# Single-head attentions re-cut into a pipeline over units on 128 partitions, in an eight-stage transformer

**Trace summary.** How to read it: one execution, slowest core, us unless ns; L and a number is a source line. 1 busy time by engine, 2 the same in 40 slices (tenths; PEclk the granted TensorE clock), 3 DMA queues, 4 the chain that set the end, 5 groups by cost and what they waited for, 6 DMA issues and landing times.

```text
span 2758.4 us, 60318 instructions
## 1 busy us (share of the span) xinstructions
PE 2474.5 (90%) x25408; PEld 1684.8 (61%) x25408; DVE 1849.8 (67%) x2647; ACT 1680.8 (61%) x2104; POOL 1083.1 (39%) x642
## 2 busy tenths in 40 slices
PE   5999899969778997668999999999999999999986
PEld 3998767756555565435566666656566566656553
DVE  6899411245774443367887878888887888788862
ACT  3566434423332112347888888888888888888873
POOL 1000000010000000047766767666766767666750
PEclk9999999977888997679999999999999999999998
DMA  4000200002000000000000000100100000000000
GB/s 136 2 2 2 65 6 1 1 1 71 1 2 1 1 1 0 1 16 2 2 2 34 9 2 1 34 9 2 34 9 2 2 34 9 2 2 2 2 5 12
DMA packets 36107, 35.98 MB, mean 13 GB/s; under 512 B 8420, under 2 KB 31612, under 8 KB 34940
## 3 DMA queue, kind: packets, MB, share of 16 engines
q1 hardware_dynamic: 35112, 32.03, 3.8%
q10 hardware_dynamic: 728, 0.11, 0.0%
HBM read 31.08 MB, written 1.05 MB: 12 GB/s over the span
## 4 chain that ended last, share of the span: by engine, by line
POOL 29%; issue 25%; PE 1%; POOLq 0%; ACT 0%; DVE 0%
POOL lt_rotated L1494 15%; POOL lt_scaled L1500 7%; POOL lt_p L1518 6%; POOL lt_xs L1510 1%; PE lt_psC L1415 1%; PE lt_psC L1423 0%; POOLq L1499 0%; PE lt_psC L1387 0%; ACT lt_gl L1569 0%; DVE lt_hT L1678 0%; POOLq L1493 0%; POOLq L1283 0%; PE lt_psD L1376 0%; PE lt_psC L1432 0%; DVE x_rows L1739 0%
## 5 line engine op out<-in xcount | busy, mean ns | idle before, releaser
L1500 POOL TENSOR_TENSOR lt_scaled<-lt_rotated,lt_norms 128x1024 f32<-128x1024 f32 x192 | 371.6, 1956 | 336.6 <-ACT lt_norms L1563 336.6
L1494 POOL TENSOR_TENSOR lt_rotated<-lt_straight,lt_crossed 128x1024 f32<-128x1024 f32 x192 | 451.4, 2372 | 31.1 <-DVE lt_crossed L1662 31.1
L145 POOL TENSOR_TENSOR ln_rstd<-ln_var,minus_half_sb 128x4 f32<-128x4 f32 x32 | 34.3, 1072 | 969.9 <-DVE ln_var L139 969.9
L1518 POOL TENSOR_TENSOR lt_p<-lt_p,lt_rsum 128x1024 f32<-128x1024 f32 x96 | 182.8, 1904 | 112.6 <-DVE lt_rsum L1719 112.6
L1668 DVE TENSOR_REDUCE lt_norm_sums<-lt_squares 128x32 f32<-128x2048 f32 x96 | 218.5, 2276 | 0.0
L1989 DVE SCALAR_TENSOR_TENSOR x_rows<-psY,route_weights,x_rows 128x128 f32<-128x128 f32 x256 | 72.0, 344 | 193.8 <-PE psY L1924 193.1
L1324 PE MATMUL lt_psA<-bank,lt_xs 128*128 128x512 f32 x384 | 194.5, 630 | 4.3 <-issue 2.4
L1959 ACT ACTIVATE hT<-psH,w_l_b 128x512 f32<-128x512 f32 x160 | 108.8, 687 | 142.6 <-PE psH L1916 139.4
L1705 DVE TENSOR_REDUCE lt_rmax<-lt_psD 128x16 f32<-128x1024 f32 x96 | 117.6, 1225 | 107.3 <-PE lt_psD L697 107.3
L1340 PE MATMUL lt_psD<-bank,lt_xs 128*128 128x512 f32 x384 | 180.7, 593 | 2.6 <-DVE lt_p L1708 2.6
L1324 PE MATMUL lt_psB<-bank,lt_xs 128*128 128x512 f32 x384 | 181.7, 596 | 0.0
(11 more groups left out here) (325 smaller groups left out, 5859.7 us busy)
## 6 DMA issues: line engine op xcount, KB each, us to landing
bank<-in_L_Wqkv SPq DMA_DIRECT2D x6, 1536.0 KB, 8.0
bank<-in_L_Wo SPq DMA_DIRECT2D x6, 512.0 KB, 9.7
bank<-in_L_ffn_w SPq DMA_DIRECT2D x1, 2048.0 KB
lt_w<-in_L_W SPq DMA_DIRECT2D x6, 341.0 KB
w_l_W<-in_L_ffn_W SPq DMA_DIRECT2D x3, 512.0 KB, 6.1
x_rows<-in_x SPq DMA_DIRECT2D x4, 256.0 KB, 4.1
ctxT_sb<-in_ctxT SPq DMA_DIRECT2D x1, 1024.0 KB, 6.1
w_l_w<-in_L_ffn_W SPq DMA_DIRECT2D x2, 512.0 KB
```

The costliest lines, as they stand in the source:

```text
L1494: nc.gpsimd.tensor_tensor(rotated[:, which, :], straight[:, which, :], crossed[:, which, :], ALU.add).then_inc(sig("qk_rotated").sem, 1)
L1500: nc.gpsimd.tensor_tensor(v3(scaled[:, which, :], H), v3(rotated[:, which, :], H), cols(norms[:, which * H:(which + 1) * H]), ALU.mult).th ...
L1518: nc.gpsimd.tensor_tensor(v3(p[:], H), v3(p[:], H), cols(rsum[:]), ALU.mult).then_inc(sig("p_ready").sem, 1)
```

**Old kernel.**

- time, median of 3 runs: 2763.17 us (2760.91 to 2764.19)
- the profiled execution: 2760.18 us, span 2758.4 us
- TensorE matmul busy: 2474.5 us, 90%
- VectorE busy: 1849.8 us, 67%
- ScalarE busy: 1680.8 us, 61%
- GpSimd busy: 1083.1 us, 39%
- mean granted TensorE clock: 0.946

**Reference program.**

```python
# L1: one head, mask, values added to x
w = softmax(q @ k.T / sqrt(128) + mask); out = w @ v          # q from layernorm(x), k and v from ctx
# L3: two ways (x to ctx, ctx to x), each with one head, mixed by a gate
char2sub = softmax(Q_char @ K_sub.T * scale) @ V_sub
sub2char = softmax(Q_sub @ K_char.T * scale) @ V_char
gate = sigmoid(concat([char2sub, sub2char], -1) @ Wg.T + bg)
out = gate * char2sub + (1 - gate) * sub2char
# last stage, six times: attention within windows of 32 tokens under a mask, then the FFN
sim = where(mask, -max, einsum('bhwie,bhwje->bhwij', q, k) * 8.0); attn = softmax(sim)
```

**Patch.**

`narrow_attention` is rewritten as a pipeline over units: scores of unit i, weighted values of unit i - 1 and projections of unit i + 1 in one step. Scores and softmax lie on all 128 partitions (two sequences abreast, 4 tiles of 64 keys); the turn of p is done in 64x64 products. The value projection reads the context directly, without GpSimd's copy. `v` and `oT` have two buffers, and the layernorm is turned in `psT`. The gate is a tanh of half the sum, whose factor and offset are folded into the two operations that mix; GpSimd takes the difference. In the local transformer, the two mask products read 64 rows each, one the upper and one the lower half of `maskT`. Semaphores start from zero, and the increments at the start are gone. The L1 mask is loaded to both halves of the partitions.

```diff
@@ -67,11 +67,11 @@
     def __init__(self, sem):
-        self.sem, self.base = sem, 1
+        self.sem, self.base = sem, 0
...
@@ -327,8 +326,6 @@
             @block.gpsimd
             def _(pool):
-                for n in names[0::2]:
-                    pool.sem_inc(k.signals[n].sem, 1)
...
@@ -341,8 +338,6 @@
             @block.tensor
             def _(pe):
-                for n in names[1::2]:
-                    pe.sem_inc(k.signals[n].sem, 1)
...
@@ -735,237 +730,270 @@
...
+        qT, kT = (sb(n, [P, GRP]) for n in ("qT", "kT"))
+        v = [sb(f"v{parity}", [P, GRP]) for parity in range(2)]
+        p, pT = (sb(n, [P, TPG, S]) for n in ("p", "pT"))
+        rmax, rsum = (sb(n, [P, TPG]) for n in ("rmax", "rsum"))
...
+        psS = k.ps(ctx, k.name("na_psS"), [P, TPG, S])
+        psT = k.ps(ctx, k.name("na_psT"), [P, GRP])
         psO = k.ps(ctx, k.name("na_psO"), [P, 2, GRP])
         psG = k.ps(ctx, k.name("na_psG"), [P, GRP])
         if mix:
...
+            oT = [sb(f"oT{parity}", [P, 2, GRP]) for parity in range(2)]
+            gate, diff, half_bias = sb("gate", [P, GRP]), sb("diff", [P, GRP]), sb("half_bias", [P, 1])
+        seqs = lambda t: t[:].unsqueeze(2).to_broadcast([P, TPG, S])
...
+        def gated_group(i):
+            return i // 2 - 1 if mix and i % 2 == 0 and 2 <= i <= U else None
+        def mixed_group(i):
+            return (i - 3) // 2 if mix and i % 2 and 3 <= i <= U + 1 else None
+        def added_group(i):
+            return (i - 4) // 2 if mix and i % 2 == 0 and 4 <= i else None
+        def norm_step(i, after):
+            starts = [-1] + [2 * n + 2 if mix else n for n in range(1, NG)]
+            return starts.index(i - after) if i - after in starts else None
...
         with nc.Block() as block:
             @block.gpsimd
             def _(pool):
...
+                def step(i):
+                    if norm_step(i, 1) is not None:
+                        norm.root(pool, norm_step(i, 1))
+                    g = gated_group(i)
+                    if g is not None:
+                        pool.wait_ge(*sig("o_read").got(2 * g + 2))
+                        pool.wait_ge(*sig("y_ready").got(g))
+                        nc.gpsimd.tensor_tensor(diff[:], oT[g % 2][:, 0, :], oT[g % 2][:, 1, :], ALU.subtract).then_inc(
+                            sig("differed").sem, 1)
+                        pool.wait_ge(*sig("differed").got(g + 1))
...
             def _(pe):
...
+                def step(i):
+                    if is_unit(i):
+                        pe.wait_ge(*sig("kT_ready").got(i + 1))
+                        pe.wait_ge(*sig("p_shifted").got(i))
                         for t in range(TPG):
...
+                            for b in range(SPT):
+                                cols = slice((t * SPT + b) * S, (t * SPT + b + 1) * S)
+                                last = nc.tensor.matmul(psS[b * S:(b + 1) * S, t, :], qT[:, cols], kT[:, cols], start=True,
+                                                        stop=True)
+                        last.then_inc(sig("s_ready").sem, 1)
+                    if is_unit(i - 1):
+                        pe.wait_ge(*sig("pT_ready").got(i))
+                        pe.wait_ge(*sig("v_ready").got(i))
+                        pe.wait_ge(*sig("o_read").got(i - 1))
+                        values = v[(i - 1) % 2]
                         for t in range(TPG):
                             for b in range(SPT):
                                 rows = slice(b * S, b * S + S)
+                                at = slice(t * P, (t + 1) * P)
                                 if mix:
...
+                                    last = nc.tensor.matmul(psO[:, b, t * S:(t + 1) * S], values[rows, at], pT[rows, t, :],
+                                                            start=True, stop=True)
                                 else:
...
+                                    last = nc.tensor.matmul(psO[rows, 0, at], pT[rows, t, :], values[rows, at],
+                                                            start=True, stop=True)
                         last.then_inc(sig("o_ready").sem, 1)
...
+                    if norm_step(i, 2) is not None:
+                        pe.wait_ge(*sig("pT_ready").got(min(i, U)))
+                        norm.turn(pe, norm_step(i, 2), lambda t: psT[:, t * P:(t + 1) * P])
+                    if is_unit(i + 1):
+                        wq, _, wk, _, wv, _, queries, context = ways[(i + 1) % W]
+                        at = (i + 1) // W * GRP
+                        if (i + 1) // W == NG - 1:
+                            norm.kept(pe, 1)
+                        pe.wait_ge(*sig("kT_ready").got(i + 1))
+                        nc.tensor.matmul(psQK[:, 0, :], wq[:], queries[:, at:at + GRP], start=True, stop=True)
+                        nc.tensor.matmul(psQK[:, 1, :], wk[:], context[:, at:at + GRP], start=True, stop=True).then_inc(
+                            sig("k_proj").sem, 1)
+                        pe.wait_ge(*sig("v_ready").got(i + 1))
+                        for t in range(TPG):
+                            last = nc.tensor.matmul(psV[:, t * P:(t + 1) * P], context[:, at + t * P:at + (t + 1) * P], wv[:],
+                                                    start=True, stop=True)
+                        last.then_inc(sig("v_proj").sem, 1)
+                    g = gated_group(i)
+                    if g is not None:
+                        pe.wait_ge(*sig("o_read").got(2 * g + 2))
+                        pe.wait_ge(*sig("x_added").got(g))
                         for half in range(2):
...
+                            last = nc.tensor.matmul(psG[:], mix[0][:, half, :], oT[g % 2][:, half, :], start=(half == 0),
                                                     stop=(half == 1))
                         last.then_inc(sig("g_proj").sem, 1)
...
+                    if is_unit(i):
+                        pe.wait_ge(*sig("p_ready").got(i + 1))
+                        norm.kept(pe, norms_turned(i))
+                        for t in range(TPG):
+                            for b in range(SPT):
+                                rows = slice(b * S, b * S + S)
+                                last = nc.tensor.matmul(psT[rows, t * S:(t + 1) * S], p[rows, t, :], ident[rows, rows], start=True,
+                                                        stop=True)
+                        last.then_inc(sig("p_turned").sem, 1)
+                    g = mixed_group(i)
+                    if g is not None:
+                        pe.wait_ge(*sig("mixed").got(g + 1))
                         for t in range(TPG):
                             last = nc.tensor.transpose(psG[:, t * P:(t + 1) * P], diff[:, t * P:(t + 1) * P], ident[:])
                         last.then_inc(sig("y_ready").sem, 1)
...
             def _(act):
...
+                def step(i):
+                    if mix and is_unit(i - 1):
+                        g, w = (i - 1) // 2, (i - 1) % 2
+                        act.wait_ge(*sig("o_ready").got(i))
+                        act.wait_ge(*sig("mixed").got(g - 1))
+                        src = psO[:, :, 0:TPG * S].rearrange("n b (t i) -> n b t i", i=S)
+                        dst = oT[g % 2][:, w, :].rearrange("n (t b i) -> n b t i", b=SPT, i=S)
+                        for b in range(SPT):
+                            last = nc.scalar.copy(dst[:, b], src[:, b])
+                        last.then_inc(sig("o_read").sem, 1)
+                    if is_unit(i):
+                        act.wait_ge(*sig("p_shifted").got(i + 1))
+                        nc.scalar.activation(p[:], p[:], ACT.Exp, scale=scale if mask is None else 1.0).then_inc(
+                            sig("p_exp").sem, 1)
+                    n = norm_step(i, 2)
+                    if n is not None:
+                        norm.keep(act, n - 1 if n else NG - 1, n, tiles_of(psT[:]), state if n else None)
+                    if norm_step(i, 1) is not None:
+                        norm.square(act, norm_step(i, 1))
+                    if is_unit(i + 1):
+                        act.wait_ge(*sig("k_proj").got(i + 2))
+                        act.wait_ge(*sig("s_ready").got(i + 1))
+                        for half, t, b in ((0, qT, ways[(i + 1) % W][1]), (1, kT, ways[(i + 1) % W][3])):
                             if b is None:
                                 last = nc.scalar.copy(t[:], psQK[:, half, :])
                             else:
                                 last = nc.scalar.activation(t[:], psQK[:, half, :], ACT.Identity, bias=b[:, 0:1])
                         last.then_inc(sig("kT_ready").sem, 1)
...
+                    if is_unit(i):
+                        act.wait_ge(*sig("p_turned").got(i + 1))
+                        act.wait_ge(*sig("o_ready").got(i))
+                        nc.scalar.copy(pT[:], turned).then_inc(sig("pT_ready").sem, 1)
+                    g = gated_group(i)
```

(104 more changed lines are left out.)

105 lines of the change are left out of this document (10 added, 95 removed).

**Forecast.** No engine was taken to limit the two attentions, where TensorE waits for softmax or copy; TensorE bounds the local transformer. 2763 - 53 - 17 - 20 = 2673 us, taken as 2677 us for clock and mask risks, range 2652 to 2712.

**Effect.** Change in run time: -3.6%.

The changed kernel takes 2663.49 us (median of four runs, 2660.55 to 2667.84) against 2763.68 us (four runs beside it): ratio 0.9639, 95% interval 0.9622 to 0.9656, so 100 us faster. The profiled execution took 2667.84 us.

The account below looks back on a forecast made before the run.

Parts of the forecast that it names:

- the likeliest case: Whole kernel: 2677 us, set above the sum of 2673 since the clock may stay low or mask products run in turn.
- L3's attention, forecast 53 us less: L3's single-head attention: filling the waits for softmax and copy, at a higher clock, takes 135 us to 82.
- the forecast's 82: L3's attention: 66 us of TensorE work pipelined at a clock of about 0.85, plus 16 us filling, draining and remaining waits.
- L1's attention, forecast 17 us less: L1's single-head attention: 48 us for 65; VectorE's work shrinks only in the softmax part, only four units to fill.
- The local transformer, forecast 20 us less: Local transformer: 64-row mask products run side by side, saving about 0.2 us per unit; 96 units give 20 us.
- its time is the unit's time: Local transformer: TensorE is busy for 95% of the steady part, so its time was taken as each unit's time.
- Semaphores from zero, forecast under 1 us: Semaphores starting from zero: claimed to give under 1 us.
- The way to the other side: Local transformer: mask products don't overlap, half-height loads cost 0.7 us more per unit, ending near 2770 us; chance of slower 0.03.

**Why the prediction was right, and which of its terms were not.**

The measured 2663.49 us lies in the forecast range of 2652 to 2712 us, 13.5 us under the 2677 us of the likeliest case. The sum came near in part because two terms that were too small, those of the attentions, were partly made up for by one that was too large, that of the local transformer; that part is luck.

**Main cause.** The two single-head attentions gave 90 us of the 100: L3's 70.0 and L1's 20.3 us. In L3, a unit followed the one before it every 16.1 us, and every 6.7 us after the change. 7.1 of these 9.5 us were won between the scores of a unit and the exp of its p, which came 9.4 us behind the scores and now comes 2.3 us behind them; 1.8 us were won between the turn of p and the next scores (3.0 to 1.2 us), the rest between exp and turn. Before, VectorE's and ScalarE's programs had other work ahead of a unit's softmax: where p was ready for the exp at 1125.0 us, ScalarE took it at 1131.2 us, behind the gate and the copies of q and k of the next unit, which had to wait for that unit's projections. VectorE began with a unit's maximum 4.5 us behind its scores on average, and 0.8 us after the change. After, the exp comes ahead of the next unit's q and k. With GpSimd's copy alone taken out of the kernel before, the exp still came 9.4 us behind the scores; with scores and softmax alone put on 128 partitions, 8.8 us; with the sigmoid put back into the changed kernel, 3.0 us. None of these alone moves it by more than 0.8 us. What is left is the new order of work on the engines, with the second buffers and GpSimd's subtraction that came with it. By subtraction: the copy gave 17.3 us of the two attentions, the width 11.9 us and the tanh 9.1 us, which leaves 52 us of 90. No run put ScalarE's or VectorE's old order back by itself, so that this order is the main cause is read from the rows and by elimination, and not isolated by an experiment.

**What one change of order is worth, shown.** With TensorE's projections of the next unit moved behind the turn of p, so that the next scores wait for them, the changed kernel takes 2704.75 us, 41 us more. That isn't the old order: from the scores to the exp it takes 2.4 us there, and the loss lies between turn and next scores, 5.6 us instead of 1.2. It shows how much of these stages hangs on the order of the same products. In L3 it splits into 14.4 us of idle time and 12.5 us in which TensorE is busy longer for the same products, at a granted clock of 0.77 instead of 0.88.

**A filled wait is paid twice.** In L3 TensorE's idle time fell by 40.5 us (54.3 to 13.8) and its busy time by 29.5 us (88.5 to 59.0), though its work at full clock stayed nearly the same, 52.3 and 51.6 us. The granted clock rose from 0.66 to 0.88. So about 29 of the 70 us are the same products run faster.

**L3's attention, forecast 53 us less (135 to 82 us): 70 us less (142.8 to 72.8 us).** The forecast said that TensorE stood for the softmax and the copy, that projections and weighted values would fill the wait, and that the clock would rise. The waits and the clock came out so. The projections already lay in that wait, though; the step that wasn't foreseen is the exp's earlier place. Of the 17 us that the term was short, 7.8 come from the stage itself, which was read as 135 us long and is 142.8 us. The other 9 are the gate (below), which the forecast priced in no term: with the sigmoid put back the stage takes 81.9 us, the forecast's 82. Of the two parts of that 82, the busy time was set too high (66 us against 62.9 with the sigmoid and 59.0 without) and the rest too low (16 us against 19.0 and 13.8). The work of TensorE did stay as it was, as the forecast took it, but it was 52.3 us and not 56: the forecast multiplied busy time by the stage's mean clock, and TensorE's busy time lay at the low level more than its idle time did (82% of the busy time, 69% of the stage).

**L1's attention, forecast 17 us less (65 to 48 us): 20.3 us less (55.7 to 35.4 us).** Four units of the same code without the gate. The 65 us held 9.3 us that belong to the stages beside it; without them the forecast was 38.7 us, 3.3 us over the measured stage.

**The parts, tried one by one.** The kernel before without the copy took 15 us less; the kernel before with scores and softmax on 128 partitions 12 us less; the changed kernel with sigmoid for tanh 9 us more; the changed kernel with full-height mask products 9 us more. Together 46 of 100 us; some were added to the old kernel and some taken from the new one, so they needn't add up. What GpSimd's subtraction, the second buffers and the joint effect of the parts give was not tried.

**The gate, not priced in the forecast.** Sigmoid costs a table load of 1.28 us ahead of the gate and another behind it, eight loads in L3 before; with tanh the stage has one. That is worth 9 us. The Trainium skill, ScalarE: Activation LUTs, section "Table sets: the hidden batching unit", lists tanh in the same set as exp, and sigmoid as the anchor of another; the loads in these traces agree. The Trainium skill, ScalarE: Activation LUTs, section "What ACT_TABLE_LOAD costs", gives about 2.66 us for a switch of sets, of which the load itself is 1.28 us and a drain the rest. A load here took 1.28 us and began 0.02 us behind the copy ahead of it; the rest is in no row here, and the measurement decides.

**The local transformer, forecast 20 us less: 8.9 us less.** This term was too large by more than half. The half-height products do run side by side and start the scores 0.21 us sooner, as forecast. The step that failed is "its time is the unit's time" for all 96 units. Three in four units save 0.21 us ahead of the scores; in the third of each group the weighted values wait for ScalarE's log of the variance, 2.20 us after the mask products before and 2.21 us after, so that only TensorE's idle time grows (0.51 to 0.73 us). And twice per group, in the first and the third unit, the load of the mask behind the output projection stands 0.33 us, which costs 0.10 us net (3.45 to 3.55 us from the projection's first product). That is 3 x 0.21 - 2 x 0.10 = 0.43 us per group, measured in many groups (61.76 to 61.33 us), and 24 groups make 10 us; with full-height products again the stretch went back from 1468.2 to 1478.4 us. Against the kernel before the gain is 8.9 us, as the stretch now starts at a granted clock of 0.50, and its first unit takes 14.61 us where it took 13.79 us. With ScalarE's log of the variance put ahead of another log the weighted values started 0.12 us sooner and the third unit became 0.1 us shorter, which shows the wait. The Trainium skill, TensorEngine Tiling (Array Packing), section "Key Properties", says that a change of tiling mode drains TensorE while tiles of one mode load and multiply in parallel. The 0.33 us ahead of a half-height load behind full-height products, where a full-height load had none, agrees with that; that the drain is the cause was argued, not isolated.

**Semaphores from zero, forecast under 1 us.** The first product starts at 3.9 us instead of 8.7, but of these 4.8 us little reaches L1's attention: it begins at 566.1, 570.2 and 570.9 us in the three kernels with the increments and at 565.5 to 567.5 us in the five without, some 2.5 us earlier on average. Not tried by itself.

**The way to the other side** was a load penalty of 0.7 us per unit for half-height mask products. There is a penalty, 0.10 us in two of four units. No row of the kernel before gave the 0.7 us, and with the forecast's own terms 96 times 0.7 us end at 2760 us and not at the 2770 us that it named.

**What to carry to other kernels.**

In a stage where no engine is busy throughout, measure how long behind the scores the exp starts, and see what else stands ahead of it in the programs of VectorE and ScalarE; put nothing between the turn of p and the next scores that can lie in the wait of the softmax. Count the gain at the clock that TensorE is then granted, since the same products also run faster. Take the borders of a stage from its first product and its end before you multiply, as a rounded window can be 8 us off. Before a saving per unit is multiplied by the number of units, look at one whole cycle of the loop and ask of each kind of unit which wait ends last behind the shortened step: here one in four swallowed it. Where a function stands between exps, choose a form that keeps their table, as tanh does for a sigmoid.

**What was not expected of the hardware.**

L2's attention, whose instructions are the same in all kernels, took 134.1 to 134.3 us in five of eight profiled executions (clock 0.80 or 0.81), 136.6 us in one (0.79) and 143.1 to 143.2 us in two (0.73), the profiled execution of the changed kernel among them. TensorE is busy for 94.5 to 95.6 us of it in the one case and for 103 us in the other. So an unchanged stage in which TensorE keeps stopping can move by 9 us with the granted clock; what picks the case stays open. It fits this that the two profiled spans differ by 92.4 us where the medians differ by 100 us.

A matrix load that differs in height from the products in flight was not issued ahead as one of the same height was: 0.33 us of standing behind the output projection, against none in the kernel before and none with full-height products put back.
